# Routing stage of a mixture-of-experts layer: maxima per batch inside the attention stage, running counts on TensorE, list products awaited in halves

## The chip, the cores and the metric

One NeuronCore of a Trainium2 chip runs the whole program; the other seven stand idle. The metric is the device time of one execution in microseconds, as the median of several. The kernel before takes 1531.58 us (three executions: 1531.34, 1531.58 and 1536.09). The execution that the profiler recorded took 1540.8 us, with a span of 1539.0 us in the trace.

## The reference

Two decoder layers over x of 16 batches x 128 positions x 256 features. Each has a self attention, a cross attention and a feed-forward part, each followed by a layernorm. The change lies in the feed-forward part of the first layer, a mixture of eight experts of which each token uses two:

```python
gate_logits = einsum('bsd,dn->bsn', x, Wg) + bg          # 2048 tokens x 8 experts
gate_weights = softmax(gate_logits)
topv, topi = top_k(gate_weights, 2)
h = gelu(einsum('bsd,ndh->nbsh', x, W1) + b1)            # exact gelu, 512 wide
h = gelu(einsum('nbsh,nhf->nbsf', h, W2) + b2)
eo = einsum('nbsf,nfd->nbsd', h, W3) + b3
out = einsum('nbsd,bsn->bsd', eo, sum(one_hot(topi) * topv))
```

The kernel doesn't run every expert on every token: it sorts the 4096 (token, expert) pairs by expert into tiles of 128 rows and runs each tile through its one expert.

## The kernel before, in words

The program is a row of stages: `prepare_weights`, `first_layer_attentions`, `route_tokens`, `run_experts`, `second_layer_attentions`, `retrieve_and_gate`. Each stage is a block in which every engine has its own instruction stream, written out by hand; they meet only at semaphores (`then_inc`, `wait_ge`). At the end of a block all engines meet at a barrier, so no engine starts a stage before the slowest one has finished the stage before. A `drain()` on VectorE makes what follows wait until what is ahead has been written.

**`first_layer_attentions`** (block up to L1218) pipelines 16 batches over slots. A window of 20 slots belongs to one batch, and each slot has one bank of query scores, which TensorE makes (L431) and VectorE reduces to row maxima (L1095 or L485). There are two such banks, so TensorE waits for the reduction of two slots ago before it fills one again. Everything else (projections, rounding, layernorms) hangs at fixed slots. The last thing done for a batch is `keep_logits` (L1172): it waits for the gate's logits of that batch in PSUM and adds the bias (L1174). In nine of the batches the next VectorE work is `row_scales` (L511 and on) of a batch to come.

**`route_tokens`** (L1236 to L1408) turns the logits into lists. SyncE issues the weight loads of the first three experts (`load_expert`, three DMAs each: W1, W2, W3). ScalarE issues the loads of the biases, waits until TensorE has transposed them (L1284), copies them (L1305), takes the exponentials for the softmax (L1307, L1308), then makes the high part of W1 of the three experts as each arrives (L1230, in `w1_first`), and waits for the last of these before the block ends. VectorE does the rest in one long chain of small instructions:

- 16 maxima (L1318) and 16 places of the maxima (L1321), then the one-hot choices (L1330) and their sum `chosen16` (L1333);
- the softmax sum and the shares (L1336 to L1340), behind the wait for ScalarE's exponentials;
- from TensorE's two products (L1289: rank of a token within its batch; L1290: count per batch and expert), running sums over the 16 batches in four doubling steps (L1348, L1349), the number of tiles of each expert (L1352 to L1356), running sums of those in three doubling steps (L1362, L1363), the owner of each tile, and the place of each token;
- choice times place (L1380), its sum, the slot (L1383), the tile and the row within the tile (L1388 to L1394), the one-hot matrices `in_tile` (L1396 to L1401) and `in_row` (L1403, two instructions, one for each choice);
- TensorE multiplies these, 16 products for each choice (L1295), and VectorE turns the sum into `row_of`, the list of rows for each tile (L1406, L1408).

**`run_experts`** begins on GpSimd with the indirect DMA that gathers the rows of tile 0 (L1448), which needs `row_of`; then TensorE turns the rows (L1464) and the first layer follows (L1490). SyncE loads the fourth expert only when the rows of tile 0 have been turned.

## Time and profile before

| | us |
|---|---|
| median of the timed executions | 1531.58 |
| the profiled execution | 1540.8 |
| its span in the trace | 1539.0 |
| first VectorE instruction of `route_tokens` | starts at 564.07 |
| last VectorE instruction of `route_tokens` | ends at 588.89 |
| first gather of `run_experts` | starts at 590.38 |

Shares of the span that the engines were busy: TensorE 85%, VectorE 65%, ScalarE 42%, GpSimd 30%. These are averages over six stages with different limits, so they say little about this change; it must be read from the stretch from 560 to 600 us and from the places where L1174 stands in the attention stage. Times in the rows are microseconds from the start of the span. A row of the timeline shows start, duration, engine, line, operation, output and inputs, shape and count; the brackets at its end say how long the engine had been idle before it and what ended that idleness. PE is TensorE, PEld its weight loads, DVE VectorE, ACT ScalarE, POOL GpSimd, SP SyncE.

### The profile page before, as it was taken

Reading aid. Unit: us, or ns where it says so; the run is one execution under the profiler, and the core shown is the slowest. Engines: PE = TensorE matmul, PEld = TensorE weight load, DVE = VectorE, ACT = ScalarE, POOL = GpSimd, SP = SyncE. Lnnn points to the kernel's source line nnn. Section 1 sums busy time; section 2 is a strip of 40 time slices with the busy share of each in tenths; the row PEclk is TensorE's granted clock in tenths of the full one; section 3 lists DMA queues with packets and bytes.
Section 4 is the critical chain, followed back from the end, with each engine's and each line's share of the span. In section 5 each row is a group of like instructions: output and inputs, shape, how many; then the busy total and the mean of one; then the engine's idle time right before and its main releaser. Section 6 shows DMA issues by size and latency. Waiting matters only on the chain. (4 is left out here: it accounts for less than half of the span.)

```text
span 1539.0 us, 29834 instructions
## 1 busy us (share of the span) xinstructions
PE 1311.3 (85%) x9313; PEld 890.4 (58%) x9313; DVE 1002.6 (65%) x3430; ACT 642.2 (42%) x1429; POOL 458.8 (30%) x619
## 2 busy tenths in 40 slices
PE   3568999999999945999999955788899975899997
PEld 1345666666665523666666633456666643788886
DVE  6468888888888543333333333688888752778886
ACT  2124555555554521322222323366666542443331
POOL 2243443433432003411111014666655320101100
PEclk8668999999999965999999986799999996899999
DMA  3343443443433135611111114965455321200000
GB/s 102 63 78 55 79 78 62 86 69 69 85 59 47 19 122 202 206 35 35 35 35 35 28 39 98 175 132 130 120 124 119 90 62 26 73 1 15 15 1 28
DMA packets 165946, 112.78 MB, mean 73 GB/s; under 512 B 32786, under 2 KB 155922, under 8 KB 165664
## 3 DMA queue, kind: packets, MB, share of 16 engines
q1 hardware_dynamic: 146816, 96.63, 28.4%
q0 software_dynamic: 3408, 9.31, 2.5%
q10 hardware_dynamic: 15568, 4.93, 1.5%
q8 instruction: 78, 1.28, 0.4%
q14 instruction: 76, 0.62, 0.2%
HBM read 46.48 MB, written 12.45 MB: 38 GB/s over the span
## 5 line engine op out<-in xcount | busy, mean ns | idle before, releaser
L931 ACT ACTIVATE first_probs<-pair 128x512 f32<-128x512 f32 x320 | 188.9, 598 | 159.7 <-PE pair L446 155.3
L1095 DVE CUSTOM_DVE_ANT_0 first_masked<-bank,kept_mask_q 128x256 bf16<-128x256 f32 x512 | 189.5, 416 | 18.7 <-PE bank L431 18.2
L431 PE MATMUL bank<-kept_stack_cross 96*128 96x256 bf16 x768 | 151.8, 281 | 18.5 <-DVE first_negmax_x L1095 9.7
L446 PE MATMUL pair<-kept_stack_cross 98*128 98x256 bf16 x768 | 148.4, 275 | 2.1 <-ACT second_probs L1983 1.9
L1499 PE MATMUL pair<-kept_w,experts_hidden_t 128*128 x312 | 141.8, 598 | 0.0
L1983 ACT ACTIVATE second_probs<-pair 128x512 f32<-128x512 f32 x192 | 111.9, 596 | 71.1 <-PE pair L446 68.8
L1541 ACT ACTIVATE experts_hidden_t<-bank,kept_b 128x128 f32<-128x128 f32 x156 | 44.8, 369 | 166.6 <-PE bank L1472 166.5
L431 PEld LDWEIGHTS bank<-kept_stack_cross 96*128 96x128 bf16 x768 | 65.7, 100 | 69.2 <-issue 23.2
L1448 POOL DMA_INDIRECT experts_expert_rows<-x_mid,kept_row_of x39 | 37.2, 955 | 213.6 <-PE bank L1464 186.3
L439 PE MATMUL pair<-kept_mask_t,kept_ident 128*128 128x512 bf16 x256 | 98.2, 383 | 1.2 <-ACT first_probs L931 1.2
L446 PEld LDWEIGHTS pair<-kept_stack_cross 98*128 98x128 bf16 x768 | 73.9, 99 | 42.2 <-ACT second_probs L1983 4.3
L1583 DVE COPY experts_hidden<-pair 128x512 f32<-128x512 f32 x39 | 27.0, 691 | 109.0 <-PE pair L1499 109.0
L1499 PEld LDWEIGHTS pair<-kept_w,experts_hidden_t 128*128 128x128 f32 x312 | 59.7, 192 | 60.4 <-issue 57.0
L487 DVE TENSOR_REDUCE second_negmax_x<-bank 128x2 f32<-128x512 f32 x128 | 84.7, 682 | 14.4 <-PE bank L431 13.8
L424 PE MATMUL bank<-kept_causal_q,kept_ident 128*128 128x512 bf16 x128 | 53.9, 421 | 25.7 <-DMA kept_stack_self<-first_parts_a 15.0
L1508 PE MATMUL pair<-kept_w,experts_hidden_t 128*128 x312 | 73.9, 380 | 1.4 <-ACT experts_hidden_t L1549 1.4
L476 PE MATMUL pair<-first_probs,kept_v_cross 128*32 128x256 f32 x1024 | 68.3, 385 | 0.5 <-ACT first_probs L931 0.5
L1549 ACT ACTIVATE experts_hidden_t<-bank,kept_b 128x128 f32<-128x128 f32 x156 | 44.7, 369 | 50.0 <-PE bank L1480 49.9
L1050 POOL TENSOR_TENSOR first_stats_a<-first_stats_a,kept_minus_half 128x1 f32<-128x1 f32 x16 | 8.8, 549 | 182.9 <-DVE first_stats_a L506 172.0
L1508 PEld LDWEIGHTS pair<-kept_w,experts_hidden_t 128*128 128x128 f32 x312 | 56.3, 190 | 8.1 <-issue 2.1
L1577 DVE COPY experts_hidden<-bank 128x512 f32<-128x512 f32 x39 | 27.0, 691 | 52.1 <-PE bank L1490 52.1
L2452 PE MATMUL bank<-kept_down_w,retrieve_hidden_t 128*128 128x256 f32 x256 | 60.5, 379 | 0.0
(459 smaller groups left out, 3156.4 us busy)
## 6 DMA issues: line engine op xcount, KB each, us to landing
kept_stack_self<-first_parts_a SPq DMA_DIRECT2D x128, 64.0 KB, 3.2
kept_w<-in_L_ffn_W SPq DMA_DIRECT2D x8, 1024.0 KB, 8.5
kept_stack_self<-second_parts_a SPq DMA_DIRECT2D x128, 64.0 KB, 3.7
kept_stack_cross<-first_parts_x_k SPq DMA_DIRECT2D x96, 64.0 KB
kept_stack_cross<-first_parts_x_q SPq DMA_DIRECT2D x96, 64.0 KB
kept_stack_cross<-second_parts_x_k SPq DMA_DIRECT2D x96, 64.0 KB
kept_stack_cross<-second_parts_x_q SPq DMA_DIRECT2D x96, 64.0 KB
expert_out<-experts_expert_done SPq DMA_DIRECT2D x39, 128.0 KB, 1.7
```

Source lines behind the costliest of these rows:

```text
L424: pe.matmul(bank[:, :], ident16, mask, start=True, stop=False, skip_group_check=True)
L431: mm = pe.matmul(out, q, k, start=mask is None, stop=True, skip_group_check=True)
L439: pe.matmul(bank[:, :], ident16, mask, start=True, stop=False, skip_group_check=True)
L446: mm = pe.matmul(out, k, q, start=mask is None, stop=True, skip_group_check=True)
L476: mm = pe.matmul(out[j * 32:(j + 1) * 32, at * D:(at + 1) * D], values[:, 2 * k + at, a, j, :], probs[j][:, k * D:(k + 1) * D], start=(a = ...
L487: return dve.tensor_reduce(negmax[:, 2 * n:2 * n + 2], bank[:, :].rearrange("p (m t) -> p m t", t=D), AX.X, ALU.max, negate=True)
L931: act.activation(probs[i % RING][:, :], key_bank[i % 2][:, :], ACT.Exp, scale=att.scale).then_inc(probs_made, 1)
L1095: ins = dve.tensor_tensor_reduce(masked[(2 * i + a) % 16][:, :], score_bank[i % 2][:, a * D:(a + 1) * D], t["mask_q"][:, a, :], -1.0, 3.0e ...
L1499: mm = pe.matmul(layer2_bank[:, :], hidden1_t[n % 2][:, k, :], t["w2"][:, bass.ds(expert, 1), k, :].rearrange("p a f -> p (a f)"), start=( ...
L1508: mm = pe.matmul(layer3_bank[:, 0:D], hidden2_t[n % 2][:, k, :], t["w3"][:, bass.ds(expert, 1), k, :].rearrange("p a f -> p (a f)"), start ...
L1983: act.activation(probs[i % RING][:, :], key_bank[i % 2][:, :], ACT.Exp, scale=att.scale).then_inc(probs_made, 1)
L2452: mm = pe.matmul(acc_bank[m // 2][:, m % 2 * D:(m % 2 + 1) * D], hidden_t[s % 3][:, m * P:(m + 1) * P], t["down_w"][:, u, :], start=(u == ...
```

## The change

- `keep_logits(b)` gets, behind its wait and ahead of the bias add, a drain, the maximum of batch b-1 and the places of batch b-2. What is left to the routing stage is the maximum of batch 15 and the places of 14 and 15.
- On TensorE the products on `chosen16` stand ahead of the biases' transposes. The totals per expert come from 16 accumulating products with 8 columns, and the running sums over batches from 16 accumulating products with 128, 120, ... 8 columns. The doubling steps on VectorE go.
- The running sum of the tiles becomes a product with a triangular mask (`upto`) and one reduction.
- ScalarE takes the exponentials ahead of the copy of the biases.
- `in_row` is made by four instructions instead of two, and TensorE waits for each half of 8 batches.
- The owner of the tiles and the integer copy of the slots move behind the list.

```diff
             def keep_logits(b):
                 dve.wait_ge(logits_made, b + 1)
+                dve.drain()
+                if b >= 1:
+                    dve.max(t["best"][:, b - 1, :], t["logits"][:, b - 1, :])
+                if b >= 2:
+                    dve.max_index(t["best_at"][:, b - 2, :], t["best"][:, b - 2, :], t["logits"][:, b - 2, :])
                 dve.tensor_tensor(t["logits"][:, b, :], small_bank[:, 0:NE], t["bg"][:, :], ALU.add).then_inc(logits_kept, 1)
...
         def _(pe):
+            pe.wait_ge(chosen_made, 1)
+            flat = chosen16[:, :, :].rearrange("p b e -> p (b e)")
+
+            for b in range(B):
+                mm = pe.matmul(ps[1][:, 0:NE], t["ones_bf"][:, :], chosen16[:, b, :], start=(b == 0), stop=(b == B - 1))
+            mm.then_inc(counted, 1)
+            pe.matmul(ps[0][:, 0:P], t["before16"][:, :], flat, start=True, stop=False)
+            for b in range(1, B):
+                mm = pe.matmul(ps[0][:, b * NE:P], t["ones_bf"][:, :], flat[:, 0:P - b * NE], start=False, stop=(b == B - 1))
+            mm.then_inc(placed, 1)
             pe.wait_ge(b12_loaded, 32)
             for k in range(2 * FH // P):
                 mm = pe.transpose(ps[2][:, k * NE:(k + 1) * NE], b_raw[:, k * P:(k + 1) * P], t["ident"][0:NE, 0:NE])
             mm.then_inc(b12_turned, 1)
-            pe.wait_ge(chosen_made, 1)
-            flat = chosen16[:, :, :].rearrange("p b e -> p (b e)")
-
-            pe.matmul(ps[0][:, 0:P], t["before16"][:, :], flat, start=True, stop=True)
-            pe.matmul(ps[1][:, 0:P], t["ones_bf"][:, :], flat, start=True, stop=True).then_inc(counted, 1)
             pe.wait_ge(in_tile_made, 1)
             for n in range(2):
-                pe.wait_ge(in_row_made, n + 1)
                 for b in range(B):
+                    if b % (B // 2) == 0:
+                        pe.wait_ge(in_row_made, 2 * n + b // (B // 2) + 1)
...
-            act.wait_ge(b12_turned, 1)
-            act.activation(t["b12"][:, :, :].rearrange("p k e -> p (k e)"), ps[2][:, 0:2 * FH // P * NE], ACT.Copy)
             act.wait_ge(less_made, 1)
             act.activation(weight[:, :, :], less[:, :, :], ACT.Exp)
             act.activation(share[:, :], gap[:, :], ACT.Exp).then_inc(weight_made, 1)
+            act.wait_ge(b12_turned, 1)
+            act.activation(t["b12"][:, :, :].rearrange("p k e -> p (k e)"), ps[2][:, 0:2 * FH // P * NE], ACT.Copy)
...
-            for b in range(B):
-                dve.max(best[:, b, :], logits[:, b, :])
-            dve.drain()
-            for b in range(B):
-                dve.max_index(best_at[:, b, :], best[:, b, :], logits[:, b, :])
+            dve.max(best[:, B - 1, :], logits[:, B - 1, :])
+            dve.max_index(best_at[:, B - 2, :], best[:, B - 2, :], logits[:, B - 2, :])
+            dve.drain()
+            dve.max_index(best_at[:, B - 1, :], best[:, B - 1, :], logits[:, B - 1, :])
...
+            dve.tensor_tensor(upto[:, :, :], iota8[:, :].unsqueeze(2).broadcast_to([P, NE, NE]), iota8[:, :].unsqueeze(1).broadcast_to([P, NE, NE]), ALU.is_ge)
             dve.wait_ge(counted, 1)
-            dve.tensor_copy(counts[:, :, :].rearrange("p b e -> p (b e)"), ps[1][:, 0:P])
-            dve.tensor_copy(run[0][:, :, :].rearrange("p b e -> p (b e)"), ps[1][:, 0:P])
-            now = 0
-            for step in (1, 2, 4, 8):
...
-            dve.tensor_scalar(tiles[:, :], run[now][:, B - 1, :], float(P - 1), 1.0 / P, ALU.add, ALU.mult)
+            dve.tensor_scalar(tiles[:, :], ps[1][:, 0:NE], float(P - 1), 1.0 / P, ALU.add, ALU.mult)
...
-            for step in (1, 2, 4):
...
+            dve.tensor_tensor(tiles_upto[:, :, :], upto[:, :, :], tiles[:, :].unsqueeze(1).broadcast_to([P, NE, NE]), ALU.mult)
+            dve.drain()
+            dve.tensor_reduce(ends[:, :], tiles_upto[:, :, :], AX.X, ALU.add)
+            dve.drain()
+            dve.tensor_tensor(base[:, :], ends[:, :], tiles[:, :], ALU.subtract)
+            dve.drain()
             dve.tensor_scalar(base[:, :], base[:, :], float(P), None, ALU.mult)
             dve.drain()
...
+            dve.wait_ge(placed, 1)
+            dve.tensor_tensor(place[:, :, :], ps[0][:, 0:P].rearrange("p (b e) -> p b e", e=NE), base[:, :].unsqueeze(1).broadcast_to([P, B, NE]), ALU.add)
...
+            half = B // 2
+            by_row = [P, half, P]
             for n in range(2):
-                dve.tensor_tensor(in_row[:, n, :, :], iota_p[:, :].unsqueeze(1).broadcast_to(by_row),
-                                  within[:, n, :].unsqueeze(2).broadcast_to(by_row), ALU.is_equal).then_inc(in_row_made, 1)
+                for b in (0, half):
+                    dve.tensor_tensor(in_row[:, n, b:b + half, :], iota_p[:, :].unsqueeze(1).broadcast_to(by_row),
+                                      within[:, n, b:b + half].unsqueeze(2).broadcast_to(by_row), ALU.is_equal).then_inc(in_row_made, 1)
+            dve.tensor_tensor(reached[:, :, :], iota_t[:, :].unsqueeze(2).broadcast_to([P, TILES, NE]),
+                              ends[:, :].unsqueeze(1).broadcast_to([P, TILES, NE]), ALU.is_ge)
             dve.wait_ge(listed, 1)
             dve.tensor_copy(lists[:, :], ps[3][:, 0:2 * TILES])
             dve.drain()
             dve.scalar_tensor_tensor(t["row_of"][:, :], lists[:, TILES:2 * TILES], float(P), lists[:, 0:TILES], ALU.mult, ALU.add)
+            dve.tensor_reduce(owner[:, :], reached[:, :, :], AX.X, ALU.add)
+            dve.memset(t["slots"][:, :, B:], 0)
+            dve.tensor_copy(t["slots"][:, :, 0:B], slots[:, :, :])
+            dve.drain()
+            dve.tensor_scalar(t["owner"][:, :], owner[:, :], float(NE - 1), None, ALU.min)
```

`best` and `best_at` move to a scope that both stages share.

## Rows read from the trace of the kernel before

**Rows 1.** Busy time in one stretch: us, PE, PEld, DVE, ACT, POOL, clock, DMA.
```profile
240.00:340.00 100.00, 96.89 (x938) 64.06 (x931) 89.22 (x390) 55.80 (x113) 43.18 (x61) 1.00 0.47 78
```

**Rows 2.** Timeline of VectorE, end of the attentions and the routing stage.
```profile
562.68 0.17 DVE L1174 TENSOR_TENSOR kept_logits<-pair,kept_bg 128x8 f32<-128x8 f32 x1 [2.34 <-PE pair L870]
564.07 1.19 DVE L1318 MAX8 route_best<-kept_logits 128x8 f32<-128x8 f32 x16 [1.22 <-PEq L106]
565.34 0.09 DVE L1321 MATCH_VALUE_LOAD route_best_at<-route_best,kept_logits 128x8 f32 x1
...
567.53 0.27 DVE L1322 TENSOR_TENSOR route_less<-kept_logits,route_best 128x128 f32<-128x128 f32 x1
...
568.89 0.29 DVE L1333 TENSOR_TENSOR route_chosen<-route_choice 128x128 bf16<-128x128 f32 x1
569.68 0.28 DVE L1336 TENSOR_REDUCE route_total<-route_weight 128x16 f32<-128x128 f32 x1 [0.50 <-ACT route_share L1308]
...
572.72 0.17 DVE L1352 TENSOR_SCALAR route_tiles<-route_run 128x8 f32<-128x8 f32 x1
...
576.93 0.49 DVE L1380 TENSOR_TENSOR route_choice<-route_choice,route_place 128x128 f32<-128x128 f32 x2
...
578.18 0.17 DVE L1388 TENSOR_SCALAR route_tile_of<-route_slot_numbers 128x32 f32<-128x32 f32 x1
...
582.58 4.49 DVE L1403 TENSOR_TENSOR route_in_row<-route_iota_p,route_within 128x2048 bf16<-128x2048 bf16 x2
588.38 0.24 DVE L1406 COPY route_lists<-bank 128x78 f32<-128x78 f32 x1 [1.32 <-PE bank L1295]
588.69 0.20 DVE L1408 SCALAR_TENSOR_TENSOR kept_row_of<-route_lists 128x39 int32<-128x39 f32 x1
```

**Rows 3.** The same timeline, of TensorE, ScalarE and GpSimd, into the experts' stage.
```profile
569.24 0.29 PE L1289 MATMUL bank<-route_chosen,kept_before 128*128 128x128 bf16 x1 [0.16 <-DVE route_chosen L1333]
582.35 1.06 ACT L1230 ACTIVATE kept_w_high<-kept_w_low 128x1024 fp32r<-128x1024 f32 x1 [4.52 <-DMA kept_w_low<-in_L_ffn_W]
587.12 1.22 PE L1295 MATMUL bank<-route_in_tile,route_in_row 128*128 128x78 bf16 x16 [0.92 <-DVE route_in_row L1403]
590.38 1.18 POOL L1448 DMA_INDIRECT experts_expert_rows<-x_mid,kept_row_of  x1 [25.67 <-POOLq L106]
593.38 0.69 PE L1464 MATMUL bank<-kept_ident,experts_expert_rows 128*128 128x128 f32 x2 [5.03 <-DMA experts_expert_rows<-x_mid,kept_row_of]
594.11 0.97 POOL L1448 DMA_INDIRECT experts_expert_rows<-x_mid,kept_row_of  x1 [0.17 <-issue]
600.35 0.69 PE L1464 MATMUL bank<-kept_ident,experts_expert_rows 128*128 128x128 f32 x2 [0.36 <-DMA experts_expert_rows<-x_mid,kept_row_of]
```

**Rows 4.** Busy time by stretches of 2 us (columns as in rows 1).
```profile
584.00:586.00 2.00, 0.99 (x16) 1.02 (x16) 2.00 (x2) 0.00 (x0) 0.00 (x0) 0.50 0.66 215
586.00:588.00 2.00, 1.08 (x18) 0.90 (x16) 1.06 (x1) 0.00 (x0) 0.00 (x0) 0.50 0.00 0
```

**Rows 5.** Timeline of VectorE and of TensorE's weight loads in the first attentions, around L1174.
```profile
251.31 0.42 DVE L1095 CUSTOM_DVE_ANT_0 first_masked<-bank,kept_mask_q 128x256 bf16<-128x256 f32 x1 [0.73 <-PE bank L431]
...
279.39 0.42 DVE L1095 CUSTOM_DVE_ANT_0 first_masked<-bank,kept_mask_q 128x256 bf16<-128x256 f32 x1 [0.21 <-PE bank L431]
...
304.16 0.16 DVE L1174 TENSOR_TENSOR kept_logits<-pair,kept_bg 128x8 f32<-128x8 f32 x1
304.24 0.41 DVE L511 TENSOR_REDUCE first_qs<-first_x 128x1 f32<-128x256 f32 x1
...
307.80 0.42 DVE L1095 CUSTOM_DVE_ANT_0 first_masked<-bank,kept_mask_q 128x256 bf16<-128x256 f32 x1 [0.44 <-PE bank L431]
...
333.01 0.42 DVE L511 TENSOR_REDUCE first_qs<-first_x 128x1 f32<-128x256 f32 x1 [0.60 <-DMA first_x<-in_x]
...
498.93 0.11 PEld L431 LDWEIGHTS bank<-kept_stack_cross 96*128 96x128 bf16 x2 [0.21 <-DVE first_negmax_x L1095]
...
518.14 0.42 DVE L1095 CUSTOM_DVE_ANT_0 first_masked<-bank,kept_mask_q 128x256 bf16<-128x256 f32 x1 [0.15 <-PE bank L431]
```

More of the change, by code:

```diff
@@ L1240, in route_tokens @@
         sb, sem = open_tensors(nc, ctx, "route")
-        best, best_at = sb("best", [P, B, 8]), sb("best_at", [P, B, 8], U32)
+        best, best_at = t["best"], t["best_at"]
         first_second = sb("first_second", [P, 2, B])
@@ L1247, in route_tokens @@
         chosen16 = sb("chosen16", [P, B, NE], BF16)
-        run = [sb(f"run_{n}", [P, B, NE]) for n in range(2)]
-        counts, place = sb("counts", [P, B, NE]), sb("place", [P, B, NE])
-        tiles, ends, ends2, base = (sb(n, [P, NE]) for n in ("tiles", "ends", "ends2", "base"))
+        place = sb("place", [P, B, NE])
+        tiles, ends, base = (sb(n, [P, NE]) for n in ("tiles", "ends", "base"))
+        upto, tiles_upto = sb("upto", [P, NE, NE]), sb("tiles_upto", [P, NE, NE])
         slots = sb("slot_numbers", [P, 2, B])
@@ L1357, in _ @@
             dve.drain()
-            dve.tensor_copy(ends[:, :], tiles[:, :])
-            at, other = ends, ends2
-            for step in (1, 2, 4):
-                dve.drain()
-                dve.tensor_tensor(other[:, step:], at[:, step:], at[:, :NE - step], ALU.add)
-                dve.tensor_copy(other[:, 0:step], at[:, 0:step])
-                at, other = other, at
+            dve.tensor_tensor(tiles_upto[:, :, :], upto[:, :, :], tiles[:, :].unsqueeze(1).broadcast_to([P, NE, NE]), ALU.mult)
             dve.drain()
-            dve.tensor_tensor(base[:, :], at[:, :], tiles[:, :], ALU.subtract)
-            dve.tensor_tensor(reached[:, :, :], iota_t[:, :].unsqueeze(2).broadcast_to([P, TILES, NE]),
-                              at[:, :].unsqueeze(1).broadcast_to([P, TILES, NE]), ALU.is_ge)
-            dve.tensor_tensor(place[:, :, :], run[now][:, :, :], counts[:, :, :], ALU.subtract)
+            dve.tensor_reduce(ends[:, :], tiles_upto[:, :, :], AX.X, ALU.add)
             dve.drain()
-            dve.tensor_reduce(owner[:, :], reached[:, :, :], AX.X, ALU.add)
+            dve.tensor_tensor(base[:, :], ends[:, :], tiles[:, :], ALU.subtract)
+            dve.drain()
             dve.tensor_scalar(base[:, :], base[:, :], float(P), None, ALU.mult)
             dve.drain()
-            dve.tensor_scalar(t["owner"][:, :], owner[:, :], float(NE - 1), None, ALU.min)
-            dve.tensor_tensor(place[:, :, :], place[:, :, :], base[:, :].unsqueeze(1).broadcast_to([P, B, NE]), ALU.add)
-            dve.drain()
-            dve.tensor_tensor(place[:, :, :].rearrange("p b e -> p (b e)"), place[:, :, :].rearrange("p b e -> p (b e)"), ps[0][:, 0:P], ALU.add)
+            dve.wait_ge(placed, 1)
+            dve.tensor_tensor(place[:, :, :], ps[0][:, 0:P].rearrange("p (b e) -> p b e", e=NE), base[:, :].unsqueeze(1).broadcast_to([P, B, NE]), ALU.add)
             dve.drain()
@@ L1384, in _ @@
             dve.drain()
-            dve.memset(t["slots"][:, :, B:], 0)
-            dve.tensor_copy(t["slots"][:, :, 0:B], slots[:, :, :])
             dve.tensor_scalar(tile_of[:, :, :], slots[:, :, :], 0.5 * P - 0.5, 1.0 / P, ALU.subtract, ALU.mult)
@@ L2764, in program @@
         t["b12"] = open_tensors(nc, middle, "kept")[0]("b12", [P, 2 * FH // P, NE])
+        t["best"] = open_tensors(nc, middle, "kept")[0]("best", [P, B, 8])
+        t["best_at"] = open_tensors(nc, middle, "kept")[0]("best_at", [P, B, 8], U32)
         with ExitStack() as stage:
```

8 lines of the change are left out of this document (2 added, 6 removed).

## The prediction

> **What bounds the kernel now.** I read the busy shares first, then the timeline of the routing stage engine by engine, then the busy time by short stretches for the DMA, and last the surroundings of each L1174 in the attentions. In the attentions TensorE is the full engine: 96.89 of 100 us, clock 1.00, with VectorE at 89.22 [rows 1]. So routing work that moves there moves beside a nearly full TensorE, onto a nearly full VectorE. In the routing stage the picture turns over. VectorE runs from 564.07 to 588.89 almost without a gap, and its chain ends the stage: the list is written at 588.89 and GpSimd's first gather starts at 590.38, 1.49 us later [rows 2, 3]. All that is cut from this chain is gained, until something else is the last to reach the barrier. The reader is to look for that something: ScalarE waits 4.52 us for the third expert's W1 and makes its high part from 582.35 to 583.41 [rows 3], and the block ends only after that. That instruction is released by a transfer, not by VectorE. It sits 5.48 us ahead of 588.89.
>
> **The routing chain, step by step.** Times as they would be if the stage still began at 564.07.
>
> Maxima and places. From the first maximum to L1322 it is 567.53 - 564.07 = 3.46 us now. A maximum takes 1.19/16 = 0.07 us from start to start, a place (567.53 - 565.34)/16 = 0.14 us, and what follows a drain starts about 0.07 us after the end of what it waits for (588.38 + 0.24, then 588.69) [rows 2]. Left are one maximum (0.15 long), a drain and one place; the place of batch 14 fits inside. That is 0.15 + 0.08 + 0.14 and some 0.15 for the other place's rest: 0.52 us. Gain 2.94.
>
> Exponentials ahead of the biases' copy. L1336 waits 0.50 us for ScalarE, and starts 0.79 us after L1333; unhindered it would start 0.20 us after it, as its neighbours do. ScalarE would be free: its copy waited for a bias transfer which is now behind it. Gain 0.59.
>
> Counts. From L1336 to L1352 it is 572.72 - 569.68 = 3.04 us. The copies and four doubling steps go. In their place VectorE waits for 16 products. The nearest row is L1295: 16 products of 78 columns with a weight load each in 1.22 us at the same clock of 0.50, the 1.2 GHz level [rows 3, 4]. Two products took 0.39 us from wait to end. So the totals are there some 1.36 us after the choice is written; lower bound 0.4 (as now), upper bound 2.3 (twice the row's pitch). The shares' arithmetic and `upto` run meanwhile. L1352 then starts 1.44 us after L1336. Gain 1.60, with bounds 2.5 and 0.6. The 16 products of the running sums take another 1.2 to 1.5 us, and they are needed only 1.8 us later: hidden; at the upper bound 0.7 us of them would show.
>
> Tiles and places. From L1352 to L1380 it is 4.21 us. After: three scalings at 0.25, the triangle product of 64 columns (0.23, between 0.17 for 8 and 0.27 for 128, plus 0.08), a reduction 0.30, a subtraction 0.24, a scaling 0.25 and the place 0.36: 2.20. Gain 2.01.
>
> Slots. L1380 to L1388 is 1.25 us, without the memset and the cast 1.15. Gain 0.10. From L1388 to L1403 nothing changes (4.40), and L1403 costs 4.49 plus 0.1 for two more starts.
>
> List products. The last 16 take 1.22 us behind the last half of L1403 [rows 3]; now only 8 are left. Gain 0.57 - 0.1 = 0.47. `reached` fits in TensorE's time.
>
> Owner and slots, now behind the list: reduction 0.38, cast, drain, minimum. Loss 0.74.
>
> Sum for VectorE: 2.94 + 0.59 + 1.60 + 2.01 + 0.10 + 0.47 - 0.74 = 6.97 us. Its end would be at 581.92. **But ScalarE ends at 583.41**, since the W1 transfers are issued by SyncE at the start of the stage, unchanged, and the DMA engines work on until about 585 us [rows 4]. So the stage gets 588.89 - 583.41 = 5.48 us shorter, and the last 1.49 us of VectorE's gain go into a new wait. It also is a cushion: the upper bounds of the products don't reach the end.
>
> **What the attentions pay.** `keep_logits` gets a drain, a maximum and a place. L1174 starts at 304.16 and L511 at 304.24, so today nothing is waited out. With the drain the first added instruction starts at about 304.32: 0.16. Then 0.07 and 0.14 [rows 2, 5]. Sum 0.37 us a batch, 15 times 5.5 us of VectorE in all. Bounds: 0.21 if the drain costs nothing, 0.54 if nothing overlaps (0.16 + 0.15 + 0.07 + 0.16). What of it reaches TensorE depends on whether VectorE stands idle before it is needed again:
> - in seven batches VectorE next idles 0.72 to 0.81 us for scores that TensorE makes at its own pace (251.31 is one of them), in one 0.44 (307.80), in one 0.60 for a row load (333.01), and in two of the last over 3.5 us. These eleven hide 0.37.
> - two early batches leave only 0.20 and 0.21 us (279.39 is one). The first of them has no place yet (0.23). Shown: 0.03 + 0.16.
> - at 498.93 TensorE's weight load waits for VectorE's reduction right behind L1174: 0.37 in full.
> - at 518.14 VectorE idles 0.15; the bias add starts 0.37 later and the reduction 0.14 later: 0.14.
> - the last batch: L1174 at 562.68 ends the stage; the added three come ahead of it, with a drain that finds nothing to wait for: 0.26.
>
> Sum 0.96 us. The bound below is the last 0.26 alone; the bound above is all 15 at 0.54, 8.1 us.
>
> The page "VectorE: DVE Perf Modes" of the Trainium skill, section "The DRAIN you can't avoid", says that after every VectorE operation the next one starts only when the pipe is empty, so that a written drain would cost nothing more. The trace has it otherwise: L511 starts 0.08 us behind the start of a 0.16 us instruction [rows 5]. By the rule the added work would be 0.21 us a batch and the price 0.3 to 0.5 us instead of 0.96.
>
> **Sum.** -5.48 + 0.96 = -4.5 us. `run_experts` is released by the gather and loads its further weights only after that, so it moves as a whole. The profiled execution of 1540.8 would be 1536.3. The timed median stands 9.2 us below the profiled execution; the change takes the same off both: 1531.6 - 4.5 = 1527.1.
>
> **Rivals.**
> 1. VectorE sets the end after all, because the transfers come sooner in an execution without the profiler (those stand 0.6% lower) or land in another order. Then the whole 6.97 count: 1531.6 - 7.0 + 1.0 = 1525.6. For it: the 1.49 us margin is 8% of the 18.3 us that the third W1 takes. Against: the DMA engines are at work until after the third W1, and nothing of the change touches them.
> 2. The gather falls into the weight loads. Now it starts with the DMA engines idle [rows 4]: their share in 584 to 586 is 0.66, so the loads end at about 585.3. After the change its instruction runs from 584.9 to 586.1 and the data move behind it; clear by 0.8 us. If not, it costs what the gather of tile 1 shows: issued at 594.11 among the loads of later experts, its rows reach TensorE at 600.35, 6.2 us, where those of tile 0 took 3.0 (593.38) [rows 3]. Price 3.2 us: 1530.3. The page "DMA: Bandwidth & Descriptors" of the Trainium skill, section "Queues, rings and completion order", says that a DMA engine takes turns between the queues that have work, packet by packet; by that rule a gather that starts early shares with the loads, which is this rival.
> 3. The insertion is paid in every batch, because a late VectorE makes a nearly full TensorE late and neither catches up: 15 x 0.37 = 5.5, net 0: 1531.6. For it: 96.89%. Against: the idle times above.
> 4. Slower. The same place, but the drain, the maximum, the value load and the search follow one another without overlap, 0.54 us, and all 15 are paid: 8.1 - 5.5 = +2.6: 1534.2. It decides from 0.37 us a batch on. Against: the maxima now start every 0.07 us though each is 0.15 long. For it: a drain in front of every one, and 0.54 exceeds the 0.44 and the 0.60 too.
>
> **Chances.** The forecast 0.62, rival 1 0.12, rival 2 0.08, rival 3 0.10, rival 4 0.08. A measurement of this kernel tells 0.3%, 4.6 us, from no change, so the line lies at 1527.0, just under the forecast. Of the forecast's share I give 0.6 to faster, as lighter DMA in unprofiled executions pulls down and hardly anything up: 0.37 + 0.12 = 0.49. Slower 0.08. Within: 0.43. Range: 1525.0 (rival 1 with the lower bound of the attentions' price) to 1530.6 (rival 2), leaving out rivals 3 and 4.
>
> **What would show it.** ScalarE's third L1230 again waits for its transfer and is the last to end before the barrier, about 19.3 us after the first VectorE instruction of the stage, with VectorE done 1.5 us before it: right. If VectorE ends behind it, the sums are too low, the 16 products above all. The first VectorE instruction of the stage should start 1.0 us later than 564.07; at 569 or more, rival 3 or 4. The wait in front of the scaling that follows the counts should be about 0.5 us. If the rows of tile 0 take 5 us or more from the gather's issue, rival 2. Wrong would be the whole argument if a stage after 600 us changed its own length.

## The result, and the profile after

The changed kernel takes 1533.78 us (median of 20 executions, 1529.91 to 1540.44). The kernel before, run in turn with it, takes 1538.3 us (median of 20, 1531.34 to 1543.74). The ratio is 0.997 [0.9958, 0.9982], so the change takes about 4.6 us off, by the interval 2.8 to 6.5. The forecast difference was -4.5 us. The forecast time was 1527.1 with a range up to 1530.6, and 1533.78 lies outside it: the level from which the difference was taken was wrong by 6.7 us.

The profiled execution took 1535.98 us, its span 1534.2 (before: 1540.8 and 1539.0). VectorE in the changed kernel, in the columns of [rows 2]:

```profile
560.90 0.17 DVE L1176 MAX8 kept_best<-kept_logits 128x8 f32<-128x8 f32 x1 [2.41 <-PE pair L870]
...
562.49 0.17 DVE L1328 MAX8 kept_best<-kept_logits 128x8 f32<-128x8 f32 x1 [1.22 <-PEq L106]
563.03 0.27 DVE L1332 TENSOR_TENSOR route_less<-kept_logits,kept_best 128x128 f32<-128x128 f32 x1
564.40 0.29 DVE L1343 TENSOR_TENSOR route_chosen<-route_choice 128x128 bf16<-128x128 f32 x1
564.61 0.28 DVE L1346 TENSOR_REDUCE route_total<-route_weight 128x16 f32<-128x128 f32 x1
565.52 0.16 DVE L1354 TENSOR_SCALAR route_tiles<-bank 128x8 f32<-128x8 f32 x1
567.71 0.49 DVE L1372 TENSOR_TENSOR route_choice<-route_choice,route_place 128x128 f32<-128x128 f32 x2
573.24 4.63 DVE L1395 TENSOR_TENSOR route_in_row<-route_iota_p,route_within 128x1024 bf16<-128x1024 bf16 x4
578.66 0.24 DVE L1400 COPY route_lists<-bank 128x78 f32<-128x78 f32 x1 [0.41 <-PE bank L1306]
579.74 0.18 DVE L1407 TENSOR_SCALAR kept_owner<-route_owner_numbers 128x39 int32<-128x39 f32 x1
```

VectorE's chain runs from 562.49 to 579.92, 17.43 us, where [rows 2] show 564.07 to 588.89, 24.82. The two waits on the way in [rows 2], 0.50 us for the exponentials and 1.32 for the list, are now none and 0.41.

TensorE, ScalarE and GpSimd over the same stretch, against [rows 3]:

```profile
564.75 0.59 PE L1291 MATMUL bank<-route_chosen,kept_ones_bf 128*128 128x8 bf16 x16 [3.96 <-DVE route_chosen L1343]
565.26 1.03 PE L1295 MATMUL bank<-route_chosen,kept_ones_bf 128*128 128x120 bf16 x15
577.92 0.70 PE L1306 MATMUL bank<-route_in_tile,route_in_row 128*128 128x78 bf16 x8 [0.43 <-DVE route_in_row L1395]
580.65 1.06 ACT L1235 ACTIVATE kept_w_high<-kept_w_low 128x1024 fp32r<-128x1024 f32 x1 [4.52 <-DMA kept_w_low<-in_L_ffn_W]
583.36 1.18 POOL L1447 DMA_INDIRECT experts_expert_rows<-x_mid,kept_row_of  x1 [20.23 <-POOLq L106]
586.29 0.69 PE L1463 MATMUL bank<-kept_ident,experts_expert_rows 128*128 128x128 f32 x2 [7.67 <-DMA experts_expert_rows<-x_mid,kept_row_of]
```

The reader is to compare two ends. VectorE is done at 579.92; ScalarE, released by the transfer of the third expert's W1, is done at 581.71. The gather follows 1.65 us later. The new last arrival is the ScalarE instruction, as forecast. From the stage's first VectorE instruction to the gather it is 20.87 us, before 26.31 [rows 2, 3].

Busy time by stretches of 2 us, the columns of [rows 4]:

```profile
580.00:582.00 2.00, 0.00 (x0) 0.00 (x0) 0.00 (x0) 1.06 (x1) 0.00 (x0) 0.50 1.04 385
582.00:584.00 2.00, 0.00 (x0) 0.00 (x0) 0.00 (x0) 1.28 (x1) 0.64 (x1) 0.50 0.87 285
584.00:586.00 2.00, 0.00 (x0) 0.00 (x0) 0.00 (x0) 0.00 (x0) 1.97 (x2) 0.50 0.22 70
```

In the kernel before the DMA share was already nothing from 586 us on, 4.4 us ahead of the gather [rows 4]; now the loads end just as the gather starts. Its rows reach TensorE 2.93 us after it (before 3.00).

Where the 4.8 us between the two profiled spans lie, piece by piece: up to the first batch's bias add -1.60 (191.26 to 189.66, ahead of nearly everything that the change touches), from there to the last bias add +0.04, from the last bias add to the gather -5.46, the gather's rows -0.07, the experts -0.77, the second attentions +3.24, the rest -0.18. Only the third of these pieces belongs to the change without doubt. That the others nearly cancel in this pair of traces is partly luck.

### The profile page after: what moved, and what is told of

The parts are those of the page before. It is cut to its first block and busy times, and to the rows that moved or that the text cites. A ratio compares the mean times of both kernels' runs of the same rounds, so it can differ in the third digit from the quotient of the medians.

```text
span 1534.2 us, 29889 instructions
## 1 busy us (share of the span) xinstructions
PE 1316.9 (86%) x9343; PEld 894.9 (58%) x9343; DVE 1001.0 (65%) x3416; ACT 641.9 (42%) x1429; POOL 458.5 (30%) x619
## 3 DMA queue, kind: packets, MB, share of 16 engines
q1 hardware_dynamic: 146816, 96.63, 27.9%
## 5 line engine op out<-in xcount | busy, mean ns | idle before, releaser
L439 PE MATMUL pair<-kept_causal_t,kept_ident 128*128 128x512 bf16 x128 | 54.0, 422 | 8.0 <-DMA kept_stack_self<-second_rows_a 6.7
```

The source lines that it names most:

```text
L439: pe.matmul(bank[:, :], ident16, mask, start=True, stop=False, skip_group_check=True)
```

## The experiments

The result left three questions: is the third W1 really what ends the stage (against: VectorE does, rival 1), what does the insertion in the attentions cost, and why does the level of the time move by more than the gain? All stage lengths below are from the first VectorE instruction of `route_tokens` to the first gather.

### How far the level moves: the kernel before and the kernel after, once more

No edit in either.

> The kernel before, unchanged, timed against itself. Theory (the level of a timed median moves from chip to chip or from call to call, and three executions were too few for it): the ratio is 1.000 within its interval, while single executions spread over 5 us or more, and the level of its medians need not be 1531.58. In its trace the routing stage up to the first gather again takes 26.3 us, within 0.2, while the lengths of the two attention stages move by 1 to 3 us from one trace to the next. Rival (the change itself slowed something else, so that its median stood 2 us over the first median of before): this kernel's median stays at 1531 to 1532.

Measured: 1537.31 (1533.76 to 1541.77, 11 executions) against 1534.89 of the same kernel (1531.52 to 1544.64, 35): 1.0012 [0.9997, 1.0028]. Its stage took 26.35 us in the trace (before 26.31).

> The changed kernel, unchanged, on one chip beside the three others of this call. Theory: from the first VectorE instruction of the routing stage to the first gather again 20.9 us (within 0.1), where the kernel before has 26.3; ratio 0.997 within 0.0015. The lengths of the attention stages differ from the earlier trace by up to 3 us, together with the time at the low granted clock. Rival (the routing stage itself varies by as much): 20.9 off by more than 0.3.

Measured: 1535.01 (1528.95 to 1543.03, 12) against 1534.74 (1532.03 to 1541.24, 25): 0.9996 [0.9979, 1.0013]. The expectation was missed: the 0.997 of the first comparison didn't come again, though the trace repeats the stage, 21.05 us, with the third W1 last and the gather 1.65 us behind it. The two intervals touch from 0.9979 to 0.9982; both allow a gain of about 3 us, but the second also allows none at all. That the first difference met the forecast so closely therefore counts for little.

The two rows of the repeated trace on which its stage rests:

```profile
580.09 1.06 ACT L1235 ACTIVATE kept_w_high<-kept_w_low 128x1024 fp32r<-128x1024 f32 x1 [4.51 <-DMA kept_w_low<-in_L_ffn_W]
582.80 1.18 POOL L1447 DMA_INDIRECT experts_expert_rows<-x_mid,kept_row_of  x1 [20.41 <-POOLq L106]
```

So single executions of one kernel spread over 10 us and more. A large part of it lies in a stage that no kernel here changes, `second_layer_attentions`. Its whole length as one stretch, columns of [rows 1], in the kernel before:

```profile
907.10:1301.90 394.80, 309.50 (x2800) 203.00 (x2800) 270.41 (x653) 204.32 (x441) 193.01 (x265) 0.90 0.49 106
```

The kernel after:

```profile
899.20:1297.30 398.10, 314.49 (x2800) 205.61 (x2800) 268.91 (x653) 204.06 (x441) 193.05 (x265) 0.88 0.48 105
```

The kernel after with the third W1 later, second run of it:

```profile
900.10:1289.20 389.10, 301.97 (x2771) 201.47 (x2800) 269.12 (x653) 203.56 (x441) 192.75 (x265) 0.91 0.50 108
```

The instruction counts are the same (29 matmul records are missing in the last), VectorE, ScalarE and GpSimd are busy within 1.5 us of each other, and in these three the length goes with the mean granted clock: 0.91, 0.90, 0.88 for 389, 395, 398 us. It doesn't explain everything: 0.89 comes with 390.8 us (the third W1 later) and with 397.8 (after, repeated), and 0.88 with 394.0 (the kernel before with the third W1 later).

### The insertion alone, the rest alone, and the insertion three times over

The next cuts are shortened; `...` stands for lines or arguments left out.

```diff
+                dve.drain()                         # insert_only: in the kernel before
+                if b >= 1:
+                    dve.max(...)
+                if b >= 2:
+                    dve.max_index(...)
-                dve.drain() ...                     # route_only: taken out of the kernel after,
+            for b in range(B): ...                  #   all 16 maxima and places in route_tokens again
+                for _ in range(3):                  # insert_x3: in the kernel after, around the three
```

> The kernel before with the drain, the maximum and the places added to keep_logits, and nothing else (the routing stage still computes all of them again). Theory: the insertion is hidden behind idle time of VectorE except in a few batches, price 0.3 to 1.0 us, ratio 1.000 to 1.001; the spacing of the bias adds in the middle batches stays 28.1 to 28.3 us. Rival 3 and 4 (paid in every batch): 5.5 to 8.1 us, ratio 1.0035 to 1.005, spacing 28.5 us or more.

Measured: 1536.57 (1532.33 to 1541.57, 12), ratio 1.0016 [1.0003, 1.0029], against the same executions of the kernel before as `base_again` with its 1.0012: not to be told from the kernel before itself. The trace says it more sharply. The bias adds of the first, the tenth and the last batch, in the second run of the kernel before:

```profile
189.89 0.16 DVE L1174 TENSOR_TENSOR kept_logits<-pair,kept_bg 128x8 f32<-128x8 f32 x1
443.79 0.16 DVE L1174 TENSOR_TENSOR kept_logits<-pair,kept_bg 128x8 f32<-128x8 f32 x1
561.40 0.17 DVE L1174 TENSOR_TENSOR kept_logits<-pair,kept_bg 128x8 f32<-128x8 f32 x1 [2.33 <-PE pair L870]
```

And with the insertion alone:

```profile
190.70 0.17 DVE L1179 TENSOR_TENSOR kept_logits<-pair,kept_bg 128x8 f32<-128x8 f32 x1
444.13 0.15 DVE L1179 TENSOR_TENSOR kept_logits<-pair,kept_bg 128x8 f32<-128x8 f32 x1
562.15 0.15 DVE L1179 TENSOR_TENSOR kept_logits<-pair,kept_bg 128x8 f32<-128x8 f32 x1
```

From the first to the tenth: 253.90 without, 253.43 with the insertion. The last six batches: 117.61 and 118.02. The eight other traces with one insertion per batch have 253.30 to 253.68 between the first and the tenth; the four kernels without it 253.56 to 253.90. The first nine batches stand 27.9 to 28.5 us apart with it and 28.1 to 28.5 without. Rivals 3 and 4, which pay in every batch, fall with that: they would have made these nine batches 3.3 or 4.9 us longer. In the last six the traces with the insertion have 118.02 to 118.06 (one, sixteen pads, 117.42), those without 117.58 to 117.61 (one 117.25). Over the whole way the two groups differ by 0.1 to 0.2 us.

That small sum hides something that the prediction didn't look at. VectorE pauses a few times in the attentions, for 0.2 to 0.6 us, with nothing in the trace that it waits for ("issue"). The four kernels without the insertion pause at the same three places, the nine with one insertion at three others. One place of each kind, in the kernel before and in the kernel after:

```profile
486.57 0.16 DVE L515 RECIPROCAL first_qo<-first_qo 128x1 f32<-128x1 f32 x1 [0.42 <-issue]
556.40 0.43 DVE L502 BATCH_NORM_STATS2 first_stats_x<-first_sum_x 128x6 f32<-128x256 f32 x1 [0.46 <-issue]
```

With the insertion the first is gone, and TensorE's wait for VectorE right behind it (L796) is 0.43 us instead of 0.78; the second is new, and TensorE waits 3.22 us for VectorE behind it (L864) instead of 2.85. So where the pauses fall weighs as much as a whole insertion. Why they move isn't shown.

> The changed kernel with the drain, maximum and places in keep_logits done three times each. One insertion adds 0.37 us by my count, so this one adds 0.74 us more per batch and ends with 1.1 us. Theory (idle time of VectorE hides it up to some 0.4 to 0.7 us a batch): now it shows in most batches: the bias adds of batches 0 and 9 stand 3 to 6 us further apart than the 253.4 us of one insertion, and those of 9 and 15 some 1.5 to 2.5 us further than 118.0. Rival 3 (each added microsecond of VectorE costs TensorE the same everywhere): 6.7 us between batches 0 and 9. Rival (VectorE has room for all of it): less than 0.5 us.

Measured: 1543.99 (1540.58 to 1547.01, 6), ratio 1.0054 [1.0034, 1.0074]. The same three bias adds of the trace (189.36, 448.37 and 569.84), and between the last two of them, from the last batch but one, a search ahead of a drain, the starts of the second and third insertion, the last search and the bias add:

```profile
189.36 0.17 DVE L1180 TENSOR_TENSOR kept_logits<-pair,kept_bg 128x8 f32<-128x8 f32 x1 [0.19 <-issue]
...
448.37 0.15 DVE L1180 TENSOR_TENSOR kept_logits<-pair,kept_bg 128x8 f32<-128x8 f32 x1
...
556.85 0.16 DVE L1179 FIND_INDEX8 kept_best_at<-kept_best,kept_logits 128x8 uint32<-128x8 f32 x1
557.09 0.17 DVE L1177 MAX8 kept_best<-kept_logits 128x8 f32<-128x8 f32 x1
...
557.47 0.17 DVE L1177 MAX8 kept_best<-kept_logits 128x8 f32<-128x8 f32 x1
...
557.61 0.16 DVE L1179 FIND_INDEX8 kept_best_at<-kept_best,kept_logits 128x8 uint32<-128x8 f32 x1
557.69 0.15 DVE L1180 TENSOR_TENSOR kept_logits<-pair,kept_bg 128x8 f32<-128x8 f32 x1
...
569.84 0.15 DVE L1180 TENSOR_TENSOR kept_logits<-pair,kept_bg 128x8 f32<-128x8 f32 x1
```

Two more insertions of 0.38 us a batch (557.09 to 557.47) make the way from the first to the tenth 5.6 us longer and the last six batches 3.4 (259.01 and 121.47 against 253.40 and 118.06 in the kernel after): 9.0 of the 15 x 0.76 = 11.4 us put in. The trace has six of the pauses named above instead of three, so a part of the 9.0 may be theirs. Either way the room beside TensorE that hides one insertion is used up by three. The same rows price the drain. Behind a search without a drain the next instruction starts 0.08 us after the search's start (557.61 to 557.69), behind one with a drain 0.24 (556.85 to 557.09): 0.16 us for a written drain, as the prediction had it. The section "The DRAIN you can't avoid" of the Trainium skill's page "VectorE: DVE Perf Modes" says that the next operation doesn't start until the pipe is empty; read as the prediction read it, a written drain would be free. The trace doesn't agree for these small instructions: 557.69 is 0.08 us behind the start of one that lasts 0.16.

> The changed kernel with the insertion taken back: all 16 maxima and places are found in the routing stage, the rest of the routing change stays. Theory (ScalarE's third W1 sets the end at 19.2 us after the first VectorE instruction of the stage, and VectorE now ends at 17.4): VectorE's chain becomes 2.9 us longer, ends at 20.4, and passes ScalarE by 1.1 us; from the first VectorE instruction to the first gather 21.9 to 22.0 us instead of 20.9 and instead of 26.3 before; ratio 0.9970 to 0.9975. So the maxima moved away are worth 1.1 us and not 2.9. Rival (each part counts in full, no floor): 23.8 us to the gather.

Measured in the trace: the stage takes 21.82 us. Three of its rows:

```profile
581.90 1.06 ACT L1230 ACTIVATE kept_w_high<-kept_w_low 128x1024 fp32r<-128x1024 f32 x1 [4.51 <-DMA kept_w_low<-in_L_ffn_W]
583.75 0.18 DVE L1403 TENSOR_SCALAR kept_owner<-route_owner_numbers 128x39 int32<-128x39 f32 x1
585.42 1.18 POOL L1443 DMA_INDIRECT experts_expert_rows<-x_mid,kept_row_of  x1 [21.18 <-POOLq L106]
```

Here VectorE ends last, 583.93 against ScalarE's 582.96, and the gather follows 1.49 us behind VectorE. VectorE's chain is 20.33 us, so the moved maxima and places are 2.90 us of it (forecast 2.94). Of those the stage gets only 21.82 - 20.87 = 0.95: the rest stands behind the third W1. Measured in time: 1535.97 (1531.45 to 1541.62, 11), ratio 1.0002 [0.9985, 1.0018], where the trace's 4.5 us were expected to show. That is a miss, and the traces give no sure cause for it. The kernel before itself, timed beside it as `base_again`, had 1537.31; by that neighbour `route_only` is 1.3 us faster.

### Is the third W1 the floor of the stage? Taking it away, and filling up VectorE

```diff
-            for e in range(AHEAD):                  # third_later: the third high part is made
+            for e in range(AHEAD - 1):              #   by ScalarE in run_experts, behind
                 w1_first(act, t, e)                 #   the first GELU of tile 0
-            act.wait_ge(t["w1_high_made"], AHEAD)
+            act.wait_ge(t["w1_high_made"], AHEAD - 1)
...
-                if AHEAD <= n + 2 < NE:
+                if AHEAD - 1 <= n + 2 < NE:
```

> The changed kernel with ScalarE's high part of the third expert's W1 moved out of the routing stage into the experts' stage, behind the first gelu, so that the barrier waits for no third W1. Theory (that transfer is what ends the stage): the stage ends with VectorE, 17.4 us after its first instruction, and the first gather starts at about 19.0 us instead of 20.9; gain 1.9 us more, ratio 0.9955 to 0.996, if the gather is not slowed. Rival 2 (the gather then falls into the weight loads, whose end stays where it is): its rows reach TensorE 4 us or more after its issue instead of 2.9, and the gain is 0 to 1. Rival (the barrier was not bound by that instruction): no change in the time to the gather.

> The same kernel as third_later, timed again beside the changed kernel. Theory (the third W1 was the last thing at the barrier, and the gather pays 0.7 us for coming among the weight loads): the gather at 18.9 us, its rows 3.6 to 3.7 us later, together 22.6 against 23.8 for the changed kernel, so 1.2 us less than it; ratio to the kernel before 0.996. Rival (what was gained is given back by the experts, as the third high part now comes late): first gather to end of the experts 1 us or more longer than the changed kernel's 313.5.

Measured: 1530.64 (1525.33 to 1536.02, 12), ratio 0.9978 [0.9965, 0.9991], and timed again 1528.86 (1523.54 to 1535.27, 9), ratio 0.9954 [0.9931, 0.9976]. The first ratio gained less than the 0.9955 to 0.996 expected, the second as much or more. The stage takes 18.91 us in both traces. The first of them:

```profile
579.08 0.18 DVE L1407 TENSOR_SCALAR kept_owner<-route_owner_numbers 128x39 int32<-128x39 f32 x1
580.75 1.18 POOL L1447 DMA_INDIRECT experts_expert_rows<-x_mid,kept_row_of  x1 [18.27 <-POOLq L106]
584.42 0.69 PE L1463 MATMUL bank<-kept_ident,experts_expert_rows 128*128 128x128 f32 x2 [6.47 <-DMA experts_expert_rows<-x_mid,kept_row_of]
```

VectorE is last again (579.26, gather 1.49 us later), and the 1.96 us that the kernel after lost to the wait are there. From the first gather to the next stage the two traces take 314.9 and 316.8 us, the kernel after 315.9 and 315.8, so the later third high part costs the experts nothing that stands clear of this spread. The gather now does run among the weight loads. Busy time of that trace, two stretches around it:

```profile
580.00:582.00 2.00, 0.00 (x0) 0.00 (x0) 0.00 (x0) 1.28 (x1) 1.22 (x2) 0.50 1.05 378
582.00:584.00 2.00, 0.00 (x0) 0.00 (x0) 0.00 (x0) 0.00 (x0) 2.00 (x1) 0.50 0.68 222
```

Its rows take 3.67 us (3.95 in the second trace) where 2.9 to 3.1 are usual: rival 2 as a mechanism, at 0.7 to 1.0 us and not at 3.2. The page "DMA: Bandwidth & Descriptors" of the Trainium skill, section "Queues, rings and completion order", says that each DMA engine takes turns between the queues for which it has work. The trace agrees so far that the gather is held up, by 0.7 to 1.0 us, which is far less than the gather of tile 1 in [rows 3].

```diff
             for e in range(AHEAD):                  # w1s_first, in the kernel after
-                load_expert(sp, d, t, e)
+                sp.dma_start(t["w1_low"][:, e, ...], ...)
+            for e in range(AHEAD):
+                sp.dma_start(t["w2"][:, e, ...], ...)
+                sp.dma_start(t["w3"][:, e, ...], ...)
```

> The changed kernel with the three W1 loads issued ahead of the W2 and W3 loads of the three experts; ScalarE's instructions stay where they are. Theory (the end was set by the arrival of the third W1 at 18.2 us after the first VectorE instruction): the third high part is done by 8 to 10 us, the stage ends with VectorE at 17.4, the first gather starts at 18.9 instead of 20.9. The gather's rows then come 3.6 to 3.7 us later as in third_later, since the loads end at the same time. Rival (GpSimd or the experts' stage sets the time): the gather at 20.9 still.

Measured: 1531.26 (1526.4 to 1534.81, 12), ratio 0.9974 [0.9959, 0.999]; the stage takes 18.92 us, the same by another way. The third W1 in its trace:

```profile
574.15 1.06 ACT L1235 ACTIVATE kept_w_high<-kept_w_low 128x1024 fp32r<-128x1024 f32 x1 [1.20 <-DMA kept_w_low<-in_L_ffn_W]
```

It starts 9.1 us after the stage's first VectorE instruction instead of 18.2, and no longer stands in anybody's way. The gather's rows take 3.18 us, where 3.6 to 3.7 were expected, though the DMA share beside it is 1.12.

> The kernel before with the third W1's high part moved into the experts' stage, as in third_later. Theory: there VectorE ends the stage 5.5 us after that instruction, so it is worth nothing: the gather at 26.3 us after the first VectorE instruction, within 0.2, its rows 3.0 us later. Rival (a barrier with the transfer still in flight costs something by itself): 25.5 or less.

Measured, the same edit in the kernel before: 1537.51 in one execution, beside 1537.88 of the kernel before; stage 26.32 us. Nothing, as VectorE was last there anyway.

```diff
+            for _ in range(6):                      # pad_a; 16 in pad_b
+                dve.tensor_scalar(lists[:, :], iota_t[:, 0:1].broadcast_to([P, 2 * TILES]), 1.0, None, ALU.mult)
+                dve.drain()
             dve.wait_ge(listed, 1)
```

> The changed kernel with six needless VectorE instructions of 78 columns, each with a drain, ahead of the wait for the list. By my count they make VectorE's chain 1.2 us longer (six times 0.27, of which 0.4 hide in the wait for TensorE). Theory (VectorE is done 1.8 us ahead of ScalarE's last instruction): the first gather stays at 20.9 us after the first VectorE instruction of the stage. Rival (VectorE sets the end): 22.1 us.

> The same with sixteen instructions, 3.9 us more by my count. Theory: the first 1.8 us of them are hidden and VectorE is last again: the gather at 22.8 to 23.0 us. Rival (VectorE sets the end all along): 24.8 us.

The ends of the stage in the trace with six instructions more:

```profile
583.19 1.06 ACT L1235 ACTIVATE kept_w_high<-kept_w_low 128x1024 fp32r<-128x1024 f32 x1 [4.51 <-DMA kept_w_low<-in_L_ffn_W]
583.53 0.18 DVE L1410 TENSOR_SCALAR kept_owner<-route_owner_numbers 128x39 int32<-128x39 f32 x1
585.89 1.18 POOL L1450 DMA_INDIRECT experts_expert_rows<-x_mid,kept_row_of  x1 [20.15 <-POOLq L106]
```

And with sixteen:

```profile
577.13 4.38 DVE L1400 TENSOR_SCALAR route_lists<-route_iota_t 128x78 f32<-128x78 f32 x16
579.69 1.06 ACT L1235 ACTIVATE kept_w_high<-kept_w_low 128x1024 fp32r<-128x1024 f32 x1 [4.51 <-DMA kept_w_low<-in_L_ffn_W]
582.67 0.18 DVE L1410 TENSOR_SCALAR kept_owner<-route_owner_numbers 128x39 int32<-128x39 f32 x1
584.34 1.18 POOL L1450 DMA_INDIRECT experts_expert_rows<-x_mid,kept_row_of  x1 [22.24 <-POOLq L106]
```

With six, VectorE's chain is 1.17 us longer (18.60) and the stage is 20.78, not longer at all. With sixteen it is 3.97 us longer (21.40) and the stage 22.89, 2.0 longer; the first 1.95 us disappeared in the wait for the third W1. This is the cushion that the prediction spoke of, measured from both sides. The times of one execution each, 1538.96 and 1533.43, say nothing at this spread: the shorter stage has the longer time.

### The products ahead of the transposes

```diff
+            pe.wait_ge(b12_loaded, 32)              # transposes_first: the old order on TensorE
+            for k in range(2 * FH // P): ...        #   (transposes, then the products)
             pe.wait_ge(chosen_made, 1)
```

> The changed kernel with the biases' transposes ahead of the products on TensorE again, as before. Theory: the products then wait for the biases' transfer (4.3 us after the start of the stage) and the eight transposes (1.0 us), where they now start 2.3 us after it, so VectorE gets its counts 3.0 us later and its chain ends at 20.4 us; ScalarE ends at 19.2, so the gather starts at about 22.0 us instead of 20.9: 1.1 us of the 3.0 show. Rival (the order on TensorE is worth nothing since the transfer is there by then): 20.9 us.

Measured: one execution of 1535.66; the stage took 21.44 us where 22.0 were expected: the biases' transfer was there 3.96 us after the start of the stage and not 4.3, and VectorE lost 2.5 us and not 3.0. Its rows:

```profile
566.97 1.02 PE L1289 MATMUL bank<-kept_ident,route_b_raw 8*128 8x8 f32 x8 [5.66 <-DMA route_b_raw<-in_L_ffn_b]
567.92 0.59 PE L1295 MATMUL bank<-route_chosen,kept_ones_bf 128*128 128x8 bf16 x16
568.55 0.17 DVE L1354 TENSOR_SCALAR route_tiles<-bank 128x8 f32<-128x8 f32 x1 [2.43 <-PE bank L1295]
```

The choice is there early now, and the biases' transfer comes 5.66 us into TensorE's idle time; so VectorE waits 2.43 us, and its chain is 19.94 us instead of 17.43. The new order is worth 2.5 us of VectorE's chain, of which the floor lets 0.6 through. Without the shorter chain ahead of it this order wouldn't matter: in the kernel before the transposes were done when the choice came.

## Why the prediction was right, and where it was wrong

**The step that failed is the anchor.** "The timed median stands 9.2 us below the profiled execution; the change takes the same off both: 1531.6 - 4.5 = 1527.1." 1531.58 was the median of three executions (1531.34, 1531.58, 1536.09). With more of them the same kernel has 1538.3, 1534.89 and 1534.74, and single ones up to 1544.64; two of the first three are at the very low end. The 9.2 us were read as a property of profiling; they were this spread. The remark about a gap of 0.6% to executions without the profiler (rival 1) rests on the same mistake: of the other profiled executions two are the lowest of their kernels' (1525.33 and, with the insertion three times, 1540.58), and the rest of those with more than one execution lie amid them (1535.98, 1535.2 and 1537.39 among others). The range held the uncertain terms of the change and none for the level. With one of 6 us either way it would have held the result, and so would a forecast of the difference alone. By its number 1533.78 comes nearest to rival 4's 1534.2, whose mechanism the traces exclude: the time alone would have pointed to the wrong cause. (The upper end of the range, 1530.6, is also 0.3 above rival 2's own sum of 1530.3.)

**That the difference came out at -4.5 is partly luck.** In the traces the stage gives 5.44 us and the attentions take back a few tenths, which makes about -5.2; the repetition measured -0.6, by its interval -3.2 to +2.0. The step from the stage's length to the timed median is therefore not shown by itself.

**The third W1 as the new last arrival: right.** Forecast: end 19.3 us after the stage's first VectorE instruction; measured 19.22, and 19.40 in the repetition. Stage forecast 26.31 - 5.48 = 20.83, measured 20.87 and 21.05. Two small errors cancel in the first of these: the transfer came 0.12 us sooner than in the kernel before, and the gather follows ScalarE by 1.65 us where the sum took VectorE's 1.49. Shown by both pads and by both ways of removing it.

**VectorE's chain: 7.39 us shorter, not 6.97.** Up to L1332 0.54 us (0.52 forecast); the reduction behind the choice 0.21 (0.20), without a wait; from the tiles to the choice times place 2.19 (2.20); `in_row` to the list 5.42 (5.33); what stands behind the list 1.26 (1.25). **The mis-sized term is the counts:** L1354 starts 0.91 us after L1346, forecast 1.44, with no wait where 0.5 us was named. The nearest row had 78 columns, 1.22 us for 16; with 8 columns they take 0.59. The upper bound of the gain, 2.5 us, could not be reached either: VectorE's own instructions between the two fill the 0.91 us, which leaves at most 2.13. The error cost nothing in the sum, since the third W1 hides VectorE's gains from 5.48 us on. VectorE ends 1.79 us ahead of it, forecast 1.5.

**The attentions' price: 0.96 forecast, about 0 to 0.4 measured.** The insertion itself costs 0.38 us (0.37 forecast), and most batches hide it. The two early batches (0.19) show nothing. The three late terms came nearly as forecast, each at its place: from the bias add at 498.03 to the next one 20.18 us instead of 19.80 (forecast 0.37), from that to the following 17.48 instead of 17.34 (0.14), and from the gate's product L870 to the last bias add 1.35 instead of 1.06 (0.26). What the sum lacked are the pauses that moved: the one at 486.57 is gone (-0.35) and one at 556.40 has come (+0.37), and two others moved in the first nine batches. The low total is thus a sum over things that the prediction didn't name, and not proof that idle time hides every insertion.

**The start of the stage: 1.0 us later forecast, 1.58 us earlier measured.** That sign reads an absolute time of two executions whose starts already differ by 1.60 us at the first bias add. It should have been taken from a point just ahead of the change.

**Wrong would be the argument "if a stage after 600 us changed its own length".** Whether it does, stays open. The three traces with a stage of 20.8 to 21.05 us (after, its repetition, six pads) have 397.5 to 398.1 us for the second attentions; every other trace has 389.1 to 395.6. Against a link stands the trace with the insertion three times: there too ScalarE is last, the stage is as short (20.53 us), and the second attentions take 392.8. If that is an effect and not chance, the kernel after gives back 3 us and more in code it doesn't touch, and that would fit the 0.9996 of the repetition. But `route_only`, at 395.5 and with a mid-sized stage, has 1.0002, which this doesn't explain. Three traces of a kind don't settle it, and no run here moves the granted clock on purpose. The granted clock goes only loosely with the length, so that it doesn't settle it either.

**The rivals.** Rival 1 (VectorE last) is false for this kernel and true for `route_only`, for sixteen pads and wherever the third W1 is out of the way. Rival 2 appears only once the third W1 is out of the way, at a third of its price or less. Rivals 3 and 4 fall with the unchanged first batches.

**Best version.** With the third W1 out of the stage, by either edit, the kernel is faster than the kernel before in all three comparisons: 0.9978 and 0.9954, or 0.9974. Against the kernel after that is shown by the stage, 18.9 us instead of 20.9; in the timings only one of them stands clear of the kernel after timed beside it, and barely (0.9976 at most against 0.9979 at least). Both edits together weren't tried.

## What to carry to other kernels

When a chain at a barrier gets shorter, look for the next arrival first: here it capped a gain of 7.4 us at 5.4, and moving that one instruction or its transfer made the stage the other 2 us shorter, though it had been worth nothing before. Forecast a small change as a difference, and take its level and its error from many executions: with three of them and a spread of 10 us, a difference that came out as forecast still gave a wrong time. A few instructions put beside a nearly full TensorE cost almost nothing while they find idle time, and most of their length beyond it; and they can move pauses of VectorE that are as long as they are.

## What the runs showed of the hardware that was not expected

- Accumulating products with 128 x 128 weights each, at a granted clock of 0.50 (1.2 GHz): 16 with 8 columns take 0.59 us, 8 with 78 columns 0.70. Few columns do make them cheaper, 0.04 against 0.09 us each, though each has its own weight load.
- The first gather follows 1.49 to 1.50 us behind VectorE when that is last (before, `route_only`, the third W1 later, W1 loads first, sixteen pads, transposes first), and 1.64 to 1.65 behind ScalarE when that is (after, its repetition, six pads, the insertion three times). One trace, `insert_only`, has 1.48. The distance tells who was last.
- From the start of a gather of 128 rows to TensorE's first instruction on them it is 2.9 to 3.1 us when the loads have ended, and 3.2 to 4.0 with weight loads beside it at a DMA share of 1.05 to 1.12 (the third W1 later, W1 loads first).
- VectorE's pauses without a visible cause, up to 0.46 us with one insertion or none, stand at the same three places in the four traces without the insertion and at three others in the nine with one.
- A stage of about 390 us with the same code took 389.1 to 398.1 us in 14 traces, twice what the change was worth, at mean granted clocks of 0.88 to 0.91.
